# Moving the lower halves of two operands by 384 bytes in SBUF, in an attention and channel-mix kernel

### What is the reference?

```python
xn = layernorm(x)                                   # x: 16 x 512 x 256, float32
k, q, v = xn @ Wk.T + bk, xn @ Wq.T + bq, xn @ Wv.T + bv
attn = softmax(causal(q @ k.T * 256 ** -0.5)) @ v
xr = mu_r * xn + (1 - mu_r) * shifted(xn)           # shifted: one token back, zero first
xk = mu_k * xn + (1 - mu_k) * shifted(xn)
ffn = sigmoid(xr @ Wr.T) * (square(relu(xk @ Wk_ffn.T)) @ Wv_ffn.T)
out = x + attn + ffn
```

### What was edited?

Four fillers are added. The one ahead of x_lo and the one ahead of mixr_lo are 96 float32 long (384 bytes on each partition), the one behind each is 32 long (128 bytes). Counted modulo 512 bytes, x_lo and mixr_lo move by 384, and every other tile stays; counted in full, the tiles between x_lo and mixr_lo move by 512 bytes, and those behind mixr_lo by 1024. No instruction is changed.

```diff
         sb("filler_a", [P, 40])
-        x_hi, x_lo = sb("x_hi", [P, NC, S], F32R), sb("x_lo", [P, NC, S], F32R)
+        x_hi = sb("x_hi", [P, NC, S], F32R)
+        sb("filler_xl", [P, 96])
+        x_lo = sb("x_lo", [P, NC, S], F32R)
+        sb("filler_x", [P, 32])
         x_first, t_first = sb("x_first", [P, NC, P]), sb("t_first", [P, NC, P])
 
         prevk, prevr = sb("prevk", [P, NC, S]), sb("prevr", [P, NC, S])
         mixk, mixr = sb("mixk", [P, NC, S]), sb("mixr", [P, NC, S])
         mixk_hi, mixk_lo = sb("mixk_hi", [P, NC, S], F32R), sb("mixk_lo", [P, NC, S], F32R)
-        mixr_hi, mixr_lo = sb("mixr_hi", [P, NC, S], F32R), sb("mixr_lo", [P, NC, S], F32R)
+        mixr_hi = sb("mixr_hi", [P, NC, S], F32R)
+        sb("filler_rl", [P, 96])
+        mixr_lo = sb("mixr_lo", [P, NC, S], F32R)
+        sb("filler_r", [P, 32])
         t_hi, t_lo = sb("t_hi", [P, NC, S], F32R), sb("t_lo", [P, NC, S], F32R)
```

### What does the profiler show before the change?

The page is one execution under the profiler, slowest core; times in us unless marked ns, Lnnn a source line. Parts: engine busy times, 40 slices in busy tenths (PEclk is TensorE's granted clock), DMA queues, the critical chain, the costliest instruction groups (busy, mean ns, idle before and its releaser), DMA issues.

```text
span 355.8 us, 7104 instructions
## 1 busy us (share of the span) xinstructions
PE 349.7 (98%) x2441; PEld 327.8 (92%) x2441; DVE 317.8 (89%) x672; ACT 271.2 (76%) x609; POOL 213.0 (60%) x178
## 2 busy tenths in 40 slices
PE   7999899999999999999999999999999999999996
PEld 6899899999999999989999998999999999999996
DVE  3789999899999989999998999999899999687855
ACT  4889789695977959697795968779596877958650
POOL 5475738285673829568283955828486582747551
PEclk9999999999999999999999999999999999999999
DMA  8506565685764758575565847656573644646003
GB/s 253 194 28 148 162 149 151 183 187 156 157 188 112 182 170 193 134 181 157 152 168 173 194 118 158 182 156 174 179 170 83 154 143 128 172 130 135 0 2 118
DMA packets 130291, 53.15 MB, mean 149 GB/s; under 512 B 108618, under 2 KB 126544, under 8 KB 130256
## 3 DMA queue, kind: packets, MB, share of 16 engines
q1 hardware_dynamic: 129552, 52.18, 55.3%
q10 hardware_dynamic: 544, 0.52, 0.5%
q0 software_dynamic: 160, 0.01, 0.0%
HBM read 27.14 MB, written 25.56 MB: 148 GB/s over the span
## 4 chain that ended last, share of the span: by engine, by line
PE 91%; ACT 4%; DMA 1%; POOL 1%; issue 1%; DVE 1%; DVEq 0%; POOLq 0%
PE psum L291 29%; PE psum L293 29%; PE psum L292 29%; PE psum L411 2%; DMA bias_rows<-in_L_attn_bv 1%; PE psum L373 1%; ACT probs L611 1%; POOL act_lo L943 1%; ACT prevr L536 1%; PE psum L359 1%; POOL bias_rows L873 0%; PE psum L334 0%; PE psum L436 0%; ACT xn L547 0%; POOL act L939 0%
## 5 line engine op out<-in xcount | busy, mean ns | idle before, releaser
L928 POOL TENSOR_TENSOR x_all<-x_all,gate 128x512 f32<-128x512 f32 x30 | 38.7, 1310 | 91.2 <-DVE x_all L806 91.2
L611 ACT ACTIVATE probs<-psum,neg_max 128x512 f32<-128x512 f32 (+1 forms) x64 | 33.6, 527 | 36.3 <-DVE neg_max L786 36.2
L899 POOL TENSOR_TENSOR mixk_lo<-mixk,mixk_hi 128x1024 fp32r<-128x1024 f32 x15 | 36.1, 2408 | 20.3 <-ACT mixk_hi L554 20.3
L291 PE MATMUL psum<-v_hi,pT_hi 128*128 128x256 f32 x160 | 45.6, 285 | 0.0
L292 PE MATMUL psum<-v_lo,pT_hi 128*128 128x256 f32 x160 | 44.3, 277 | 0.0
L293 PE MATMUL psum<-v_hi,pT_lo 128*128 128x256 f32 x160 | 44.3, 277 | 0.0
L943 POOL TENSOR_TENSOR act_lo<-act,act_hi 128x512 fp32r<-128x512 f32 x31 | 39.6, 1299 | 0.0
L899 POOL TENSOR_TENSOR mixr_lo<-mixr,mixr_hi 128x1024 fp32r<-128x1024 f32 x16 | 38.4, 2401 | 1.1 <-ACT mixr_hi L554 1.1
L291 PE MATMUL psum<-w_hi_vf,act_hi 128*128 128x256 f32 x128 | 36.2, 283 | 1.1 <-POOL act_lo L943 1.1
L939 POOL TENSOR_TENSOR act<-relu 128x512 f32<-128x512 f32 x32 | 32.8, 1049 | 5.8 <-ACT relu L618 5.8
L291 PE MATMUL psum<-w_hi_r,mixr_hi 128*128 128x256 f32 x128 | 36.0, 281 | 0.0
(11 more groups left out here) (129 smaller groups left out, 1267.6 us busy)
## 6 DMA issues: line engine op xcount, KB each, us to landing
prob_rows<-probs SPq DMA_DIRECT2D x15, 640.0 KB, 2.9
raw_w<-prob_rows SPq DMA_DIRECT2D x60, 160.0 KB, 4.3
x_all<-in_L_attn_x SPq DMA_DIRECT2D x15, 512.0 KB, 4.7
out<-x_all SPq DMA_DIRECT2D x15, 512.0 KB, 4.1
xn_rows<-xn SPq DMA_DIRECT2D x14, 512.0 KB, 2.6
raw_qk<-xn_rows SPq DMA_DIRECT2D x56, 128.0 KB, 3.4
x_all<-in_L_attn_x SPq DMA_DIRECT2D x2, 256.0 KB, 4.1
out<-x_all SPq DMA_DIRECT2D x4, 128.0 KB, 1.7
```

The lines of the kernel that those rows point to most:

```text
L291: nc.tensor.matmul(dst, s_hi, m_hi, start=(n == 0), stop=False)
L611: nc.scalar.activation(probs[:, PROB_AT[i]:PROB_AT[i] + (i + 1) * P], score_tile(i, (i + 1) * P), ACT.Exp, bias=neg_max[:, i:i + 1], accum ...
L899: nc.gpsimd.tensor_tensor(lo[:, :, :], whole[:, :, :], f32(hi[:, :, :]), ALU.subtract).then_inc(lo_ready, 1)
L928: nc.gpsimd.tensor_tensor(x_all[:, b % SLOTS, two, :], x_all[:, b % SLOTS, two, :], gate[b % 2][:, two, :], ALU.add).then_inc(y_ready, 1)
```

### What were the times without the change?

| what | before |
| --- | --- |
| time, median of 3 runs | 357.6 us (357.48 to 357.9) |
| time of the profiled execution | 357.64 us |
| its span | 355.8 us |
| TensorE matmuls busy | 349.7 us (98%), 2441 instructions |
| TensorE weight loads busy | 327.8 us (92%), overlapping the matmuls |
| VectorE, ScalarE, GpSimd busy | 317.8, 271.2, 213.0 us |
| chain of work that ended last | PE 91%, ACT 4%, all others 1% or less |
| granted TensorE clock | full speed (mean 1.0) over the span |

### What was expected?

The prediction took TensorE to bound the kernel and subtracted 256 loads x 4 ns = 1.0 us: 357.6 - 1.0 = 356.6 us. It gave 8 chances in 10 to between 354.3 and 359.0 us.

### What happened to the run time?

Change in run time: -0.51%.

The changed kernel takes 355.8 us (median of 6 runs, 355.30 to 355.94) against 357.55 us for the kernel before beside it: a ratio of 0.9949, 95% interval 0.9938 to 0.9959. The profiled execution has a span of 354.1 us (355.8 before). TensorE is as full as it was and holds the same share of the chain.

The account below looks back on a forecast made before the run.

Parts of the forecast that it names:

- TensorE bounds the kernel, and only fetching can change: Whole kernel: TensorE is busy 98% of the span; only addresses move, so only its fetch time for moved tiles can change.
- The likeliest case: Gates and value projection: only the lower half's load gets its 4 ns back, 256 loads, 1.0 us faster, 356.6 us.
- The other sum that was offered: Gates and value projection: all three passes come down to 277 ns, 768 x 4 ns = 3.1 us faster.
- Only the two stages whose weights move are in the sum: The forecast gain counted only matmuls reading x_lo or mixr_lo as weights, 256 loads x 4 ns = 1.0 us.
- The strongest way to the other side: Both stages and scores: new offset costs 4 ns per load (256 and 96), 1.4 us, 359.0 us; slower by over 0.2%: 0.26.

### Why the direction was right and the sum was not

**The main cause.** TensorE's matmuls of 256 columns run in one of two rhythms, 118 or 113 ns from start to start. Before, gates, value projection and channel mix were in the slow one in nearly every batch (all but the last gates and parts of the first and last channel mix), and with its tiles at the old offsets a stage that began slow stayed slow to its end, or to a break in its row of matmuls. With the lower half of a stage's weights 384 bytes further on modulo 512, it drops into the fast rhythm after about six to nine matmuls, in every batch. Moving x's lower half alone brought 357.7 to 356.03 us, moving the lower half of the gate's mix alone 356.76 us; shifting everything behind by the same 512 and 1024 bytes without a new offset modulo 512 left 357.52 us (ratio 0.9998), and putting 512 bytes between the halves left 357.75 us (ratio 1.0006).

**TensorE bounds the kernel, and only fetching can change: right.** The matmuls' count and order are the same, 2441 of them. The stages' changes, read off the starts of the matmuls, add up to -1.70 us, the whole difference of the spans (355.8 to 354.1 us).

**The likeliest case, the 4 ns of 256 loads of the lower halves, 1.0 us: wrong, and this is the step that failed.** The loads did fall from 192 to 188 ns, but 4 ns for every three matmuls is not the price: 24 matmuls take 2.83 us in the slow rhythm and 2.72 us in the fast one, about 14 ns for every three. All three passes came down together, 281 to 277 or 278 ns, not only the one that loads the lower half. Nor is the long load tied to the lower half: in a run with four float32 matmuls ahead of the channel mix it passed to the upper half (191 ns, the lower half's 188), and the matmuls stayed at 281 ns. Gates and value projection gave 1.03 + 0.82 = 1.85 us in place of 1.0. The other sum that was offered, 768 x 4 ns = 3.1 us, had all three passes right, but not that the first six to nine of each stage's 24 matmuls stay slow, nor the costs below.

**Only the two stages whose weights move are in the sum: wrong.** The channel mix, none of whose tiles has a new offset modulo 512, gave the largest part, 45.41 to 43.97 us, by inheritance: it follows the value projection without a break and keeps its rhythm. With x's lower half alone moved it fell to 44.02 us; with the mix's alone, and the value projection slow, it stayed at 45.43. With six matmuls of 512 columns put between the two it went back to 118 ns a matmul, every address unchanged. The kernel before shows the same by itself: its last attention, directly behind a slow channel mix, goes at 118 ns, the fifteen others at 113.

**The strongest way to the other side, a cost of the new offset: it happened, beside the gain.** The prediction put it at 4 ns for each of 256 loads in the two stages and 96 in the scores, 1.4 us, in place of the gain. The two stages paid nothing; the scores rose by 0.42 us, and t, where x_lo is the moving operand and which the sum had left out, by 1.03 us. In the scores it is mostly the new offset of x_lo itself: with x's lower half moved and the channel mix ahead kept slow they still took 3.52 us a batch, against 3.50 before and 3.53 in the changed kernel. Two things meet in t. The matmul that streams x_lo takes longer (t rose 0.46 us with x's lower half alone), and the fast rhythm of the gates makes the first three 512-column matmuls behind them take 232 ns instead of 227 (0.26 us with the mix's alone). Together they cost more than their sum, 1.03 us: t's matmuls then take 226 to 236 ns, 232 on average.

**So 356.6 us came near 355.8 us in part by luck:** a gain in two stages almost twice as large as forecast, one in a third stage that was not foreseen (1.44 us), and costs of 1.45 us that were left out of the sum.

The Trainium skill, TensorE: Matmul & The Clock Gate, section "Step-by-step: what each phase is for", says that weights and moving operand come through two read ports, so that loading the next weights takes no SBUF read bandwidth from the running matmul. Taken alone that gives the offsets no way to matter, and the time would be unchanged; the ratio of 0.9949 says otherwise here, and the measurement decides. What in the chip the two rhythms are was not shown.

What stays open: why a stage whose halves have equal offsets modulo 512 doesn't leave the slow rhythm, and what starts a stage in the fast one at such offsets, as the last gates and fifteen of the sixteen attentions of the kernel before do. Only one new offset was tried, so whether others do as well or spare t is not known, nor whether it counts against the upper half's offset or the moving operand's.

### What carries over to other kernels?

Where matmuls follow one another without a gap, compare the start-to-start time of stages with the same shape: 2.83 against 2.72 us for three stages in each of 16 batches is about 5.3 us of room here, and a kilobyte of fillers on each partition won 1.75 us of it net. Try the offset of one operand at a time and read every stage, above all the next one, since a rhythm is handed on: two moves that won 1.67 and 0.94 us alone won 1.75 together. A weight tile that another stage streams can cost there what it wins here, so a copy that is read only as weights in one stage (the mix's lower half, act's) is the cleaner thing to move. Even so the stage behind paid a little here: 0.26 us in t, 0.19 us in the scores.

### What did the runs show that was not expected?

- TensorE has a memory of this kind at all: at the very same addresses 24 matmuls of 256 columns took 2.72 us behind a stage in the fast rhythm and 2.83 us behind six matmuls of 512 columns. Without any edit, gates at the old offsets go at 118 ns in fifteen batches and at 113 in the last.
- What is fast for 256 columns is slow for 512: behind a fast stage the first three matmuls of 512 columns take about 232 ns, and 227 after that. A fast stage isn't the only thing that does this: behind the channel mix that stayed slow after four float32 matmuls, six of them took 224 to 236 ns.
- VectorE's busy time fell by 9 us (317.8 to 308.8) with no sign of an effect on the time. It is one tiny operation (var_eps, 128x4), which takes either 155 or about 1,345 ns; its mean fell from 1,048 to 377 ns. With x's lower half alone it stayed at 1,046 ns, and the kernel was still 1.67 us faster.
